# Feed-forward tiles in four PSUM regions, a table load and several splits in other places, and another order at the opening of a language-model tower

**Profile.** One profiled execution on the slowest core, in us unless ns is written; L12 is line 12 of the kernel. 1 busy time (PEld: TensorE's weight loads), 2 busy tenths in 40 slices (PEclk: granted clock), 3 DMA queues, 4 the chain that ended last, 5 costly groups with the idle time before them and its releaser, 6 DMA issues.

```text
span 1004.4 us, 16876 instructions
## 1 busy us (share of the span) xinstructions
PE 875.8 (87%) x5552; PEld 676.1 (67%) x5552; DVE 611.1 (61%) x1896; ACT 723.1 (72%) x1600; POOL 630.9 (63%) x600
## 2 busy tenths in 40 slices
PE   6999657999988998889888998899889988998876
PEld 5888545677865786568656875677567855786563
DVE  4565525777684658475847684767566765668321
ACT  6654236998678768886888687877787787868713
POOL 6000038999684878478857874887669775768520
PEclk9999867999999999999999999999999999999997
DMA  9232341001000200020001100010001000000000
GB/s 260 33 105 105 133 129 53 1 1 54 2 1 1 74 1 1 1 60 16 1 1 35 41 1 1 22 54 1 1 22 53 2 1 22 1 2 1 1 21 21
DMA packets 21206, 33.55 MB, mean 33 GB/s; under 512 B 2513, under 2 KB 18033, under 8 KB 21121
## 3 DMA queue, kind: packets, MB, share of 16 engines
q1 hardware_dynamic: 17360, 19.01, 5.8%
q0 software_dynamic: 3760, 13.48, 4.9%
HBM read 17.80 MB, written 14.68 MB: 32 GB/s over the span
## 4 chain that ended last, share of the span: by engine, by line
PE 51%; DVE 14%; ACT 12%; issue 8%; POOL 1%; DMA 0%; DVEq 0%; ACTq 0%; POOLq 0%
PE ps L972 15%; PE ps L1097 10%; PE ps L1081 8%; ACT probs L747 6%; PE ps L1069 5%; DVE probs L870 5%; PE ps L1070 4%; PE ps L1049 3%; ACT turned_sb L754 3%; PE ps L1043 2%; DVE q_both L887 1%; DVE xn L859 1%; PE ps L1044 1%; DVE sums L877 1%; ACT q_both L764 1%
## 5 line engine op out<-in xcount | busy, mean ns | idle before, releaser
L712 POOL TENSOR_SCALAR probs<-probs,sums 128x512 f32<-128x512 f32 (+3 forms) x512 | 546.4, 1085 | 200.7 <-DVE sums L879 200.3
L870 DVE CUSTOM_DVE_ANT_0 probs<-ps,causal,slope 128x512 f32<-128x512 f32 (+3 forms) x512 | 259.4, 547 | 81.0 <-PE ps L1070 79.1
L747 ACT ACTIVATE probs<-probs,least 128x512 f32<-128x512 f32 (+3 forms) x512 | 282.0, 553 | 23.3 <-DVE least L870 18.8
L754 ACT ACTIVATE turned_sb<-ps 128x1280 f32<-128x1280 f32 x128 | 157.4, 1230 | 89.4 <-PE ps L1081 89.4
L1069 PE MATMUL ps<-k_hi,q_both 128*128 128x512 f32 (+3 forms) x512 | 185.9, 363 | 33.4 <-DVE least L870 31.8
L1097 PE MATMUL ps<-turned_sb,token_rows 128*64 128x512 f32 (+3 forms) x1024 | 152.0, 438 | 29.6 <-ACT turned_sb L754 29.6
L1081 PE MATMUL ps<-ident,probs 128*128 128x128 f32 x1280 | 166.0, 278 | 4.0 <-POOL probs L712 4.0
L1070 PE MATMUL ps<-k_lo,q_both 128*128 128x512 f32 (+3 forms) x512 | 154.5, 327 | 0.0
L1097 PEld LDWEIGHTS ps<-turned_sb,token_rows 128*64 128x64 f32 x1024 | 74.7, 136 | 116.8 <-issue 100.4
L1081 PEld LDWEIGHTS ps<-ident,probs 128*128 128x128 f32 x1280 | 147.8, 144 | 7.0 <-POOL probs L712 5.4
L1069 PEld LDWEIGHTS ps<-k_hi,q_both 128*128 128x128 f32 x512 | 98.2, 192 | 78.8 <-DVE least L870 54.8
(11 more groups left out here) (191 smaller groups left out, 1446.6 us busy)
## 6 DMA issues: line engine op xcount, KB each, us to landing
out_dram<-token_rows SPq DMA_DIRECT2D x7, 512.0 KB, 2.9
early_rows<-made SPq DMA_DIRECT2D x4, 768.0 KB, 3.6
token_table<-made SPq DMA_DIRECT2D x4, 768.0 KB, 5.3
rows<-in_L_tok_codebook_dram SPq DMA_DIRECT2D x4, 512.0 KB, 8.0
early_values<-xn SPq DMA_DIRECT2D x4, 512.0 KB, 3.0
token_table<-xn SPq DMA_DIRECT2D x4, 512.0 KB, 4.4
w_f<-in_L_tok_W_dram SPq DMA_DIRECT2D x2, 512.0 KB, 6.3
w_f<-in_L_tok_W_dram SPq DMA_DIRECT2D x4, 256.0 KB, 8.1
```

Of the source, the lines that this page charges most:

```text
L712: ins = pool.tensor_scalar(at, at, recip[:, s % P_RING, q:q + 1], None, ALU.mult)
L747: act.activation(at, at, ACT.Exp, bias=least[:, s % P_RING, q:q + 1], scale=-1.0, accum_out=sums[:, s % P_RING, q:q + 1]).then_inc(exped, 1)
L754: act.activation(turned_sb[:, s % 2, :], turn_ps, ACT.Copy).then_inc(moved, 1)
L870: dve.tensor_tensor_reduce(out=probs[:, s % P_RING, at], in0=bank(unit % 2)[:, UNIT_AT[q]:UNIT_AT[q] + P * (q + 1)], in1=causal[:, at], sc ...
```

**Starting point.**

| what | before |
|---|---|
| time, median of 3 runs | 1006.28 us (1006.02 to 1006.45) |
| the profiled execution: its time, its span | 1006.18 us, 1004.4 us |
| mean granted TensorE clock of it | 0.965 of full speed |
| busy: PE, ACT, POOL, DVE | 87%, 72%, 63%, 61% |
| PE busy in 388 to 440 us, in 440 to 493 us | 44.24 of 52 us, 50.72 of 53 us |
| PE busy in 125 to 170 us (from table to layer), clock there | 27.06 of 45 us, 0.65 |
| Gelu on a feed-forward tile | 687 ns, 64 times |
| ScalarE table load ahead of the Gelus of a batch | 1283 ns, 8 times |
| last four products g of a batch begin at | 311.04, 416.04, 519.39, 624.38 us, ... |
| early_rows, a DMA of 768 KB | 3.6 us to landing |

**Computes.**

```python
rec = gelu(codebook @ W1 + b1) @ W2 + b2          # 2048 x 256, hidden 1024
h = rec[x]                                        # 8 x 512 tokens
n = layernorm(h); tok, pos = n[..., :128], n[..., 128:]
q, k, v = rotate(pos @ Wq), pos @ Wk, tok @ Wv    # 16, 4, 4 heads of 64
att = q @ k.T / 8 + slope[head] * (i - j)         # causal
e = exp(att - max(att)); att = e / (1 + sum(e))
h = h + (att @ v) @ Wo
n = layernorm(h)
h = h + gelu(n @ U1 @ V1 + c1) @ U2 @ V2 + c2     # rank 64, hidden 1024
```

**Change tried.** The third and fourth of each four feed-forward tiles go to the bank of queries and keys and to the output bank. ScalarE's copy of the transposed tile stands after the sixth Gelu of a batch, and an Exp on one element after the eighth; another such Exp stands ahead of the layer. VectorE takes the splits of y and of the last hidden tile at other places in the slot or in the next slot, TensorE the first transpose y in the first list, and the turn ahead of u. The second half of d always has the bank of its own that only the last batch had. The first slots take queries and keys at their end. W1 is loaded and split in four pieces by half columns; sine and exponential of the angles come at the sixth hidden tile; the row part of early_rows is stored ahead of the position part; the second batch's gathers stand ahead of the slots.

```diff
@@ -161,6 +162,10 @@
     def twice(t, n):
         return t.rearrange("p (n d) -> p n d", n=n).unsqueeze(2).broadcast_to([P, n, 2, D])
 
+    def w1_part(n):
+
+        return n % KD, slice(n // KD * HID // 2, (n // KD + 1) * HID // 2)
+
     flat = lambda t: t[:, :, :].rearrange("p a b -> p (a b)")
 
     halves = {6: (wv_hi, wv_lo, wv_f[:, :]),
...
@@ -183,9 +188,10 @@
                     .then_inc(rows_in[i % 2], 16)
 
             load_rows(0)
-            for k in range(KD):
-                sp.dma_start(w1_f[:, k, :], g["W1"][k * P:(k + 1) * P, :]).then_inc(w1_in[k], 16)
-                if k == 0:
+            for n in range(2 * KD):
+                k, cols = w1_part(n)
+                sp.dma_start(w1_f[:, k, cols], g["W1"][k * P:(k + 1) * P, cols]).then_inc(w1_in[n], 16)
+                if n == 1:
                     sp.dma_start(b1_col[:, :], g["b1"].rearrange("(k p) -> p k", p=P), allow_slow_non_contiguous=True)\
                         .then_inc(b_in, 16)
             for k in range(4):
...
             for i in range(NC):
                 of_chunk = lambda t: t[i * CH:(i + 1) * CH, :].rearrange("(t p) n -> p t n", p=P)
+                sp.wait_ge(row_kept, 2 * i + 2)
+                sp.dma_start(of_chunk(g["early_rows"])[:, :, 0:DIM], made[:, :, 0:DIM]).then_inc(early_in, 16)
                 sp.wait_ge(pos_normed, i + 1)
-                sp.dma_start(of_chunk(g["early_rows"]), made[:, :, :]).then_inc(early_in, 16)
+                sp.dma_start(of_chunk(g["early_rows"])[:, :, DIM:DIM + P], made[:, :, DIM:DIM + P]).then_inc(early_in, 16)
                 sp.dma_start(of_chunk(g["table"])[:, :, 0:DIM + P], made[:, :, :]).then_inc(g["left_in"], 16)
                 if i < NC - 1:
...
@@ -275,15 +283,17 @@
                                    ACT.Copy).then_inc(v_kept, 1)
 
             ct_highs(0)
-            for k in range(KD):
-                act.wait_ge(w1_in[k], 16)
-                act.activation(w1_hi[:, k, :], w1_f[:, k, :], ACT.Copy).then_inc(w1_high, 1)
-            act.wait_ge(trig_in, 1)
-            act.activation(sin_t[:, :], ang[:, :], ACT.Sin).then_inc(trig_out, 1)
-            act.activation(half[:, :], ang[:, :], ACT.Sin, scale=0.5).then_inc(trig_out, 1)
-            act.activation(slope[:, :], ls[:, :], ACT.Exp).then_inc(trig_out, 1)
+            for n in range(2 * KD):
+                k, cols = w1_part(n)
+                act.wait_ge(w1_in[n], 16)
+                act.activation(w1_hi[:, k, cols], w1_f[:, k, cols], ACT.Copy).then_inc(w1_high, 1)
             for n in range(STEPS):
                 i, m = divmod(n, KH)
+                if n == 5:
+                    act.wait_ge(trig_in, 1)
+                    act.activation(sin_t[:, :], ang[:, :], ACT.Sin).then_inc(trig_out, 1)
+                    act.activation(half[:, :], ang[:, :], ACT.Sin, scale=0.5).then_inc(trig_out, 1)
+                    act.activation(slope[:, :], ls[:, :], ACT.Exp).then_inc(trig_out, 1)
...
@@ -374,16 +384,17 @@
             wide = lambda t: t[:, :].unsqueeze(2).broadcast_to([P, HEADS, D // 2])
 
             ct_lows(0)
+            for n in range(2 * KD):
+                k, cols = w1_part(n)
+                dve.wait_ge(w1_high, n + 1)
+                dve.tensor_tensor(w1_lo[:, k, cols], w1_f[:, k, cols], w1_hi[:, k, cols].bitcast(F32), ALU.subtract)\
+                    .then_inc(w1_low, 1)
             dve.wait_ge(ang_in, 32)
             step(dve.tensor_scalar(turns_i[:, :], ang[:, :], 0.15915494309189535, None, ALU.mult))
             step(dve.tensor_copy(turns[:, :], turns_i[:, :]))
             for part_of_turn in (6.28125, 1.93500518798828125e-3, 3.01991598e-7):
                 step(dve.scalar_tensor_tensor(ang[:, :], turns[:, :], -part_of_turn, ang[:, :], ALU.mult, ALU.add))
...
@@ -464,8 +475,8 @@
                     pe.wait_ge(hid_made, n - 1)
                 cols = slice(m * P, (m + 1) * P)
                 for k in range(KD):
-                    if n == 0:
-                        pe.wait_ge(w1_low, k + 1)
+                    if n == 0 or n == KH // 2:
+                        pe.wait_ge(w1_low, n // (KH // 2) * KD + k + 1)
                     pe.matmul(hid_bank(n), w1_hi[:, k, cols], ct_hi[:, i % 2, k, :], start=k == 0, stop=False)
                     pe.matmul(hid_bank(n), w1_lo[:, k, cols], ct_hi[:, i % 2, k, :], start=False, stop=False)
                     mm = pe.matmul(hid_bank(n), w1_hi[:, k, cols], ct_lo[:, i % 2, k, :], start=False, stop=k == KD - 1)
...
@@ -527,25 +538,34 @@
 FF_RING = 4
 LAG = 2
 P_RING = LAG + 1
-
-
-def first(s):
-
-    i, j = divmod(s, HEADS)
+EARLY = 2
+
+
+def queries_and_keys(s):
+
     out = []
     if s % 2 == 0 and s // 2 + 1 < ALL // 2:
         out.append(("q", s // 2 + 1, 0))
     if s % 4 == 1 and (s + 3) // 4 < ALL // REP:
         out.append(("k", (s + 3) // 4, 0))
+    return out
+
+
+def first(s):
+
+    i, j = divmod(s, HEADS)
+    out = [] if s < EARLY else queries_and_keys(s)
     if i + 1 < B and j == 7:
         out.append(("x", i + 1, 0))
+    if i >= 1 and j == 8 + LAG:
+        out.append(("y", i - 1, 0))
     return out
 
 
 def second(s):
 
     i, j = divmod(s, HEADS)
-    out = []
+    out = queries_and_keys(s) if s < EARLY else []
     if i >= 1:
         b = i - 1
         if b < B - 1 and 1 + LAG <= j < 1 + LAG + NT:
@@ -553,24 +573,31 @@
         if s == ALL + 1 + LAG:
             out += [("w", b, 0), ("w", b, 1)]
         if j == 8 + LAG:
-            out += [("y", b, 0), ("y", b, 1)]
+            out.append(("y", b, 1))
         if j == 9 + LAG:
             out.append(("u", b, 0))
         if j == 10 + LAG:
-            out += [("f", b, 0), ("f", b, 1), ("f", b, 2), ("f", b, 3), ("g", b, 0), ("g", b, 1), ("f", b, 4), ("f", b, 5),
-                    ("g", b, 2), ("g", b, 3), ("f", b, 6), ("f", b, 7)] + [("g", b, m) for m in range(4, KF)]
+            out += [("f", b, m) for m in range(4)]
+            for m in (4, 6):
+                out += [("g", b, m - 4), ("g", b, m - 3), ("f", b, m), ("f", b, m + 1)]
+            out += [("g", b, m) for m in range(4, KF)]
         if j == 13 + LAG:
             out += [("d", b, 0), ("d", b, 1)]
     return out
 
 
+def burst(s):
+
+    return ("f", s // HEADS - 1, 0) in second(s)
+
+
 def two_banks():
 
 
     out = []
     for s in range(SLOTS):
         out += [("s", s, j) for j in range(len(UNITS))] * (s < ALL)
-        out += [use for use in second(s) if use[0] == "f"]
+        out += [use for use in second(s) if use[0] == "f" and use[2] % 4 < 2]
         out += [("W", B - 1, m) for m in range(2)] * (s == ALL - 1)
     return out
 
...
@@ -643,18 +671,22 @@
     def a_of(*use):
         return home.get(use, a_bank)
     before = {}
-    for shared in (lambda kind, m: kind in "qkx" or (kind, m) == ("y", 1),
-                   lambda kind, m: kind in "ud" or (kind, m) in (("y", 0), ("g", 0))):
+    for shared in (lambda kind, m: kind in "qkx" or (kind, m) in (("y", 1), ("f", 2), ("f", 6), ("d", 1)),
+                   lambda kind, m: kind == "u" or (kind, m) in (("y", 0), ("g", 0), ("d", 0))):
         uses = [use for use in every if shared(use[0], use[2]) or (use[0] == "w" and use[1] < B - 1 and shared("u", 0))]
         before.update(zip(uses[1:], uses))
     emptied = {"q": lambda p, m: (q_low, 2 * p + 2), "k": lambda c, m: (k_low, c + 1),
                "x": lambda b, m: (x_low, b + 1),
                "w": lambda b, t: (h_added, NT * b + t + 1),
                "y": lambda b, k: (y_low, KD * b + k + 1), "u": lambda b, m: (u_low, b + 1),
+               "f": lambda b, m: (ff_made, KF * b + m + 1),
                "g": lambda b, m: (z_low, b + 1), "d": lambda b, n: (d_added, 2 * b + n + 1)}
 
-    def d_bank(n, m):
-        return a_bank if n == B - 1 and m == 1 else c_bank
+    d_bank = (c_bank, a_bank)
+
+    def f_bank(n, m):
+
+        return bank(RING_NO["f", n, m] % 2) if m % 4 < 2 else (a_bank, o_bank)[m % 4 - 2]
 
     def last_w(m):
 
...
@@ -719,15 +751,16 @@
                                             bounds_check=ROWS - 1).then_inc(signal, 16)
 
             pool.memset(minus_half[:, :], -0.5).then_inc(start, 1)
-            gather_first(slice(0, DIM + P), g["early_rows"], rows_in)
+            gather_first(slice(0, DIM + P), g["early_rows"], first_rows_in)
             pool.wait_ge(g["values_in"], 16 * ROWS // T)
             gather_first(slice(DIM + P, ROW), g["early_values"], first_values_in)
+            gather(1)
             pool.wait_ge(start, 1)
             for s in range(SLOTS):
                 i, j = divmod(s, HEADS)
                 if 1 <= s <= ALL:
                     normalize(s - 1)
-                if i + 1 < B and j == 1:
+                if i >= 1 and i + 1 < B and j == 1:
                     gather(i + 1)
                 if i >= 1 and j == 5 + LAG:
                     root(("y", i - 1))
...
@@ -795,6 +828,8 @@
                     act.wait_ge(w_full, NT * ((p - O_RING) // PAIRS + 1))
```

(68 more changed lines are left out.)

**Effect.** The kernel now needs 3.3% less time.

The changed kernel takes 970.86 us (median of 4 runs, 969.55 to 972.62) against 1006.15 us measured beside it (4 runs); the ratio is 0.967, 95% interval 0.9638 to 0.9703. The profiled execution of the changed kernel has a span of 970.3 us.

What follows compares the result with a forecast made beforehand. TensorE was taken as filled between batches but held by four waits around each feed-forward, busy 44.2 of 52 us. Gains of 25 (batches), 7 (layer start) and 2 (opening) sum to 34 us: 972 us, range 962 to 985.

Steps and rivals of the forecast that it cites:

- Feed-forward and last product: Around each batch's feed-forward, shorter TensorE waits: net about 3.5 us in each of seven batches, 1 in the last, 25 us.
- Four regions: Feed-forward: four tiles ready when the Gelu table comes remove 1.5 us; TensorE then outruns Gelu and waits some 1.5 us.
- The second bank: Last product of a batch: its second half no longer waits for the addition emptying its bank, 0.9 us.
- 3 of the 5.3 us: After the feed-forward: scores behind VectorE's minima (2.9 us) and values behind ScalarE's turned tile (2.4) lose 3 us together.
- Start of the layer: Layer's start: 5 us from taking table load and gathers out of the chain, 2 from later query product and smaller store.
- The table load (1.3): Layer's start: taking the table load out of the chain of waits gives 1.3 us, part of the 5.
- the gathers (4 x 1.05 and a little): Layer's start: taking the second batch's gathers from ahead of the second normalization gives 4 x 1.05 us and a little.
- the later query product: Layer's start: the later query product, together with the smaller last store, gives 2 us more.
- Opening: TensorE's 4.7 us wait for W1's low half: half columns and postponed angles give 3 us, three table loads take back 1.
- The forecast way to a slower time: Third and fourth tiles hold TensorE's queue ahead of the scores, 2 us in eight batches: 1022 us; chance of slower 0.05.

**Why the prediction came out right, and where its steps missed.**

The forecast was 972 us, in a range of 962 to 985; 970.86 us was measured, 35 us less than before. The main cause is the end of each batch: in the profiled executions the period from one batch's norm to the next fell from 104.3 to 101.0 us (by 3.0 to 3.2 us between periods in which TensorE's clock did the same), and the ends of the eight batches give some 23 us of the 34 us between the two spans.

Three parts, each put back alone, account for that period. With ScalarE's copy of the turned tile and the fetch of the Exp table put back behind the hidden tile, the kernel took 985.0 us, 14 more: 1.3 us a batch by the order itself, and 1.6 us more in the four of six batches in which TensorE's clock fell behind the longer wait. The old kernel has no such fall in that place, so only the 1.3 us are a gain of the change. With the second half of the last product put back in the bank of the first it took 977.7 us, 7 more and 1.1 a period; with the feed-forward tiles put back into two regions 976.5 us, 6 more and 0.8 a batch. The three make 3.2 of the 3.3 us of a period. The times scatter by 2 to 3 us; the other orders changed at the end of a batch (the splits and transposes of y, the turn ahead of u) were not put back alone.

That the sum held so closely is in part luck. The forecast gave 25 us to the batches, 7 to the start of the layer and 2 to the opening; the profiled executions gave 23.2, 6.8 and 4.1, the last by a part that the forecast left out.

- *Feed-forward and last product, 3.5 us a batch and 25 us in all.* 3.3 us a period was measured, and 23 us. The forecast's own terms (1.5, 0.9 and 3, less 1.5) add up to 3.9, not 3.5, and two of them were wrong in size. Four regions were to remove 1.5 us of waiting for Gelu and bring 1.5 us back, as TensorE would outrun Gelu: only 0.5 us of such waiting was left, and the net was some 0.8 us in place of nothing. The second bank, put at 0.9, was worth 1.1.
- *3 of the 5.3 us of waits for minima and for the moved tile.* This step failed in part: 2.0 us went, and a wait of 1.0 us for the normalized tile, which the forecast did not have, came in. The wait for the moved tile fell from 2.4 to 0.9 us. That for the minima was blamed on VectorE's split of the last hidden tile, and stayed at 2.4 of 2.9 us. Its largest piece lies elsewhere, over 10 us before the first Gelu, as the timelines of the old and then of the changed kernel show:

```profile
397.87 0.39 PE L1069 MATMUL ps<-k_hi,q_both 128*128 128x256 f32 x1 [1.96 <-DVE least L870]
```

```profile
484.65 0.39 PE L1130 MATMUL ps<-k_hi,q_both 128*128 128x256 f32 x1 [1.94 <-DVE least L910]
```

  There a tiny operation of VectorE on the sums, 0.17 us in most places, stands ahead of the minima; it takes 0.9 us in the old kernel and 1.4 in the changed one, and ends as GpSimd's addition of c2 ends (rows below). The change did take one of two splits of y from ahead of it (1.29 us of splits before, 0.68 after), but the operation on the sums then only began earlier and took longer. At 0.17 us it would shorten the wait by some 0.7 us in the old and 1.2 in the changed kernel, an estimate from these rows; no run isolates it.

  With the split of the hidden tile put back alone the kernel took 968.5 us, no slower.
- *Start of the layer, 7 us.* 6.8 us between the layer's first operation and the first norm, but not by the terms of the forecast. The table load (1.3) and the gathers (4 x 1.05 and a little) add up to more than the 5 written for them. The gathers were priced at their length on GpSimd, and this step failed: put back alone they change nothing that the time shows (971.2 us), and in the profiled execution the transposes behind them start 0.7 us later. Of the 6.8 us, 3.9 stand ahead of the first exponential, which starts 21.0 us behind the layer's first operation in the old kernel and 17.1 in the changed one; there the table load and the later query product lie. The rest stands between it and the first product with the values, where TensorE was granted 0.50 to 0.86 of full speed in the old kernel (150 to 170 us) and full speed in the changed one. No run puts the table load or the query product back alone, so the shares stay open.
- *Opening, 3 us less 1 for the table loads.* This step failed in the profiled execution. The first product came 2.7 us earlier (8.8 in place of 11.5 us), but by the ninth hidden tile the execution was 0.4 us behind the old one (36.5 and 36.2), as the Gelu of the first tile waited for the biases, TensorE for that Gelu, and the clock fell. In five of six other executions with the same opening it did not fall, and the ninth tile began at 34.1 to 35.1 us, some 1 to 2 us ahead of the old kernel. What brought the 4.1 us of the table stage was not in the forecast of the opening. The change also has the transpose of the tokens one hidden tile later in a chunk (TURN_AT 6 in place of 5), which neither the list of changes nor the printed part of the diff has: 3.2 us (put back alone, 2.6 us of waits in three places return and the kernel takes 973.6 us). At the end of the stage TensorE is idle 8.8 us in place of 10.1; the last store of early_rows, now 256 KB in place of 768, lands in 2.3 us in place of 3.6, which fits, though no run isolates it.

The forecast way to a slower time, that the third and fourth tile would hold up TensorE behind the emptied query and output banks, did not come about: no such wait stands in the changed kernel's list.

**What to carry to other kernels.**

When a function of another table set interrupts a steady loop, look at what ScalarE has to do between the end of the interruption and the first result that the loop waits for, and move out of it what is ready earlier: here a copy of 1.2 us and a table load of 1.28 us, the load fetched by an activation on one element. A wait in a list belongs to a place: find its longest instance in the timeline before crediting a reorder with it. And where several small waits sit at one join, price each by the chain behind it, not by its own length. When a part is put back alone, look at the granted clock too: here the longer wait of the kernel in between brought a fall of the clock that neither the old nor the changed kernel has in that place, and its 14 us are more than the part gained.

**What the runs showed of the hardware.**

With ScalarE's order put back, TensorE's clock fell behind a wait of 2.1 to 2.2 us in four of six batches: 16 products that take 2.38 us at full speed took 3.97 us in the batch whose stretch shows 0.84. Waits of 1.67 to 1.69 us in the same place in the old kernel were not followed by it in any of six batches, though one of 1.69 us at the start of the layer was, with the gathers put back. In the old and in the changed kernel the clock fell behind the wait of 1.93 to 1.97 us for the minima in four of seven batches each; old kernel, the 8 us behind that wait in two successive batches (column after the engines: granted clock):

```profile
397.87:405.87 8.00, 8.00 (x37) 6.02 (x39) 4.72 (x17) 5.67 (x13) 7.38 (x8) 0.79 0.00 1
502.85:510.85 8.00, 8.00 (x52) 5.95 (x53) 5.53 (x18) 7.16 (x19) 7.62 (x8) 1.00 0.01 2
```

The period with the first of them is 105.0 us, that with the second 103.4; in the changed kernel 101.8 with such a fall and 100.4 without. So this wait, which the change left in place, costs about 1.5 us more in some batches than its length.

The same at the opening. In two executions TensorE waited 2.4 and 2.2 us for the first Gelu, and the clock fell; in five with the same opening it waited 0.6 to 1.2 us, and it did not. First 25 us of the changed kernel and of the kernel with the transpose of the tokens one tile earlier, where that wait was 2.4 and 0.6 us:

```profile
0.00:25.00 25.00, 15.77 (x70) 13.10 (x71) 11.21 (x22) 14.35 (x22) 15.79 (x31) 0.93 0.94 259
```

```profile
0.00:25.00 25.00, 17.48 (x86) 14.50 (x87) 11.84 (x23) 16.03 (x25) 15.79 (x31) 1.00 0.94 260
```

Behind the longer wait the opening's products stand 0.43 us apart (16.25 and 16.67 us) at a granted clock of 0.50, and 0.23 from 20.00 us on at 1.00, the half and the full level. The Trainium skill says in "TensorE: Matmul & The Clock Gate", "Part 1: The HAM clock gate", that the array's clock is throttled to half unless activity releases it; the two spacings agree.

GpSimd's addition of c2 to a batch's rows seems to hold up VectorE. In the timelines of the old and of the changed kernel:

```profile
394.49 2.38 POOL L737 TENSOR_TENSOR token_rows<-token_rows,c_row 128x1024 f32<-128x1024 f32 x1
...
396.00 0.90 DVE L877 TENSOR_SCALAR sums<-sums 128x4 f32<-128x4 f32 x1
```

```profile
481.28 2.37 POOL L770 TENSOR_TENSOR token_rows<-token_rows,c_row 128x1024 f32<-128x1024 f32 x1
...
482.29 1.40 DVE L917 TENSOR_SCALAR sums<-sums 128x4 f32<-128x4 f32 x1
```

The sums end at 396.90 and 483.69 us, 0.03 and 0.04 behind the addition, though one began 0.9 and the other 1.4 us earlier; this is read from rows of both kernels, no run isolates it. The Trainium skill, in "SBUF — State Buffer", "SBUF: two separate sides", describes an SBUF port pair that GpSimd and some of VectorE's operations share, and that the one that starts first holds for its whole instruction; the rows agree.

A change of ScalarE's table cost 1.28 us and next to nothing more: in the old kernel the load begins 0.01 us after the key copy ends (420.58), and the exponential 0.02 us after the load (421.87). The Trainium skill, in "ScalarE: Activation LUTs", "What ACT_TABLE_LOAD costs", gives 1283 ns for the load, which agrees, and 1380 ns of drain beside it, which this trace does not show; the measured row decides. The activation on one element that fetches the table takes 0.20 us itself.
